# A two-layer attention kernel: first batch split by halves from PSUM, three normalisations moved to GpSimd, whole-fill maxima, a new order table

## The chip, the core and the metric

The kernel runs on one core of a Trainium2 chip. Time is device time in microseconds of one execution, the median of three runs. The profile is one further execution, recorded by the hardware.

## What is computed

```python
x = L0_attn_x                                        # (4, 1024, 128) f32
x = x + causal_attention(layernorm(x), W_qkv, W_out)  # 16 heads of 8
x = x + Re(ifft(fft(layernorm(x)) @ w_freq)) + bias
x = x + causal_attention(layernorm(x), Wq, Wk, Wv, Wu) + bu
x = x + top2_of_8_experts(layernorm(x), wg1, bg1, wg2, w_in, w_out)
```

## The kernel before

Each of the two attention layers is worked off as 16 groups: four heads of one of the four batches. There are 32 groups, and per group

- 18 `score` items: TensorE multiplies queries by keys into a pair of PSUM banks (L721, for diagonal blocks after a mask product, L718), and VectorE takes block maxima of the 1024 columns (L1416, `take_scores`). After the last one VectorE folds them (`low`, L1425), GpSimd casts the result into two bf16 rows (L1286, L1288), TensorE transposes these (`shift`, L730), VectorE copies (L1609) and SP writes them by DMA into `q_rows` (L609): the row maximum becomes two more rows of the product that follows.
- 36 `unit` items: the transposed scores again, now shifted, one bank each (L753); ScalarE takes their exponential (L1056); GpSimd zeroes what the causal mask forbids (L1306).
- 12 `values` items: four heads' products with the values (L776); then `copy` (ScalarE, L1104), `out` (TensorE L739, VectorE L1620 and L1622).

Precision is kept by splitting q and k into three bf16 parts (cast, subtract, cast, subtract), which are stored to DRAM and loaded again as rows of 48 (`rows`, L480 and L484, nine loads for each of two tiles per group). For batch 0 of layer 0 the steps are `part` items on ScalarE and VectorE (L1149, L1656, L1153, L1660); all later batches use `split` items on GpSimd. Only group 0's heads are stored first; the other heads' stores (`first_stores` a second time) follow group 0's loads.

Before its projections a batch is normalised: `stats` on VectorE (L1468, L1472), `rstd` (Newton steps, L523 to L534), `norm` (eight rows of 128), `turn` (transposes, L786). `on_vector` says which engine takes `rstd` and `norm`: VectorE for the first normalisation of layer 0 (s == 0) and one late case, GpSimd (L1324) otherwise.

Every engine follows one list, `ORDER`, in order; it is spelt by `LINES`, a letter for each item: u unit, r score, v values, H shift, O out, c copy, w rows, x everything else in the sequence of `steps_between`. TensorE, VectorE, ScalarE and GpSimd each take the items that are theirs and wait on semaphores for the others. SP takes the loads, the stores and the shifts' DMAs in the same order. Scores use two PSUM bank pairs in turn, units three single banks.

In the order before, batch 1's and batch 2's `stats` and `rstd` stand early in the head, and batch 1's turns and projections stand ahead of the first `score`.

Of the kernel before, what the change touches and what calls it, by code (L numbers as in the profile page):

```python
# [125 lines left out]
def masks_before(n, pb):  # L126
# [11 lines left out]
FULL, ROWS2, LOWER, DIAGONAL = range(4)  # L138
FILL_KIND = (FULL, FULL, FULL, FULL, ROWS2, ROWS2, LOWER, DIAGONAL, DIAGONAL)
# [6 lines left out]
    "xxxxxxxxxxxxxxxxxxxxxxxxxxxxwwwxxxxxxxxxxxrxxxxxxxrrrrrrrrrrrrrrrrrrrHrrr",  # L146
    "uuuruxxuruuruvuuxvuvruruxuvcruuxruruvuruxruuxrvuruuruvuruxHxuurrvuurxruuvruuw",
    "urvuvrxuruuvcruxOxuruuvruuxrxuruvuvxxuruurvcxuuruvxruuruxxxxxvuuvuuHuruvuuuuvuuuwvxvrvxcr",
    "uuruxOuruxruuvrxuruuxruurvxuvuruxxruurvcxxruurvuruuruvuruxxHuuvxxruruuvuruuvrxuruuw",
    "uruvuvxruruuvcxruuurvuOuruuvvruuuvcruruuvruruuvruuruvuruuuvHururuuvruuuwr",  # L150
    "uruvuvruruuvcruuurvuOuruuvvruuxruvcruxruvruruuvuruuxxuuuHvuurvuuuruvxuruuwr",
    "uuruuruuuruvruuurvuruvcxuruuvOxuruxruuvvruuruvcxxruruuvuruurvuuHuvruruuvuwr",
    "uuvruuruvuvruruuvcruuurvuOuruuvvruuuvcruruuvruruuvruuxxuuuvuuHruvuuuwvrrvvx",
    "uuruvcuruuruOuuruvrurxuuvurvuruuxvcrxruuvruuxxruvruruuvruuxruruvuHuuxrurxuvuruw",
    "uvruvuruuruvcruuxOxuruuvruurxxuruvuvruurxxruuvcruuruvuruxxHuuvxxruruuvuruuvrxuruuwv",
    "uruuvrxuuruvurxuurvcxruuvOuruxruvuvruuruvcuruuvruuxxuuuvuHuruvuuuvruruuvuwr",
    "uuvruvxuruuvcruuruOuuruvrxuruuvvuruuvcxrxruuvruuuvruruuvruuxruvHxuuurruuuruwvr",
    "uuruvvuruuvcruruuvOuruuvvruuuvcruruuvruuruvuruuruvuruuxxuuuHvuuruvuuwrvvxrvc",
    "uuruOuururuuvruuruvurxuuvruuruvcurxuxrvuruuvruurxxuvruruuxruvuHururuvuruxruw",
    "uvruvurxuuruvcruuxOxuruuvruurxxuruvuvruurxxruuvcruuruvuruxxHuuvxxruruuvuruuvrxuruuwv",  # L160
    "uruuvrxuuruvurxuurvcxruuvOuruxruvuvruuruvcuruuvruuxxuuuvuHuruvuuuvruruuvuwr",
    "uuvruvxuruuvcruuruOuuruvrxuruuvvuruuvcxrxruuvruuuvruruuvruuxruvHxuuurruuuruwvr",
    "uuruvvuruuvcruruuvOuruuvvruuuvcruruuvruuruvuruuruvuruuxxuuuHvuuruvuuwrvvxrvc",
    "uuruOuururuuvruuruvurxuuvruuruvcurxuxrvuruuvruurxxuvruruuxruvuHururuvuruxruw",
    "uvruvurxuuruvcruuxOxuruuvruurxxuruvuvruurxxruuvcruxxxxxruuruvurxuuvHuuvxruruxuvruruuvuwr",
    "uxruruuvuruvruuuvcruuruvOuruuvvruuuvcruruuvruuxxuuuvuHuruvuuuvruruuvuwr",
    "uuvruvxuruuvcruuruOuuruvrxuruuvvuruuvcxrxruuvruuuvruxxruruuvuruuvHuurxxuuurvuw",
    "uruvuvuuvcuuruvOuxruuvruvururuuurxvcuuruvruuxvruxruuvruxxruurxruurxuruvHuuuvruwrvvx",
    "urxxruuvcrxxOuruxxruxxruruvurxxuuvruvuruurvcxuurxuvrurxuxuruvurxHuuvruxxuuurvuuruuvxuuuwr",
    "uuruuuruuruvruuvruuuvcxruuruvOxuxruruvuvuruxruruuvcruuurvuvHuurruvuruuvruw",  # L170
    "uurvuruuruvuruvuruuvcruuruvOuruuvvruxruurxruuuvcruuxxuuuvuHuvurxuuvruruuwv",
    "uruuvruuruvuvrxuruuvcruuurvuOxuxruruvuvurxruuvcrxrruuvrvurxHuuxxxvuururvuuxxuuvruurxrxxxxxuw",
    "uuvvuuruvcuuruvuuuvuvxuOuruuvcruuxurvruuvxruuuruvruxruuuvruuruuruuuwvHvvxrrvc",
    "uuuOuruuruvxuruuruuruuruvxuvruuruvcxuruuvrxuruuvuruuvrxuruuvururuuuwvHvrxrvvcr",
    "uuuOuururxuuruvruxruuvruvuruuvcruuruvruuvruruuuvruxxuHuuvruruuuruvurxuw",
    "uvruvuruuruvcuruuruvOuxruuvvruuuvcxruruuvxruuruvurxuuvruruuuvruuruuuHvrurxuvvr",
# [1690 lines left out]
```

## Time and profile before

| | before |
|---|---|
| median of 3 runs | 1080.44 us (1079.07 to 1080.46) |
| span of the profiled execution | 1080.8 us |
| TensorE matmul busy | 1012.5 us, 94% |
| VectorE busy | 883.4 us, 82% |
| ScalarE busy | 764.9 us, 71% |
| GpSimd busy | 530.1 us, 49% |

The span is that of one execution, 0.4 us above the median. Busy time of TensorE contains waits, since matmuls are pipelined and their ends are modelled. Times in the rows count from the span's start.

### The profile page before, as it was taken

How to read it: one execution, taken by the hardware profiler on the slowest of the kernel's cores; microseconds unless marked ns; L12 is line 12 of the kernel's file. 1: busy time of each engine (PE TensorE's matmuls, PEld its weight loads, DVE VectorE, ACT ScalarE, POOL GpSimd, SP SyncE). 2: the span in 40 equal slices, each digit the busy share in tenths (PEclk: the TensorE clock that was granted, in tenths of full speed). 3: DMA queues.
4: the chain of work that ended last, by engine and by line, in shares of the span. 5: the costliest groups of instructions: out<-in, count | busy, mean ns of one | idle time of the engine just before them, and what ended most of it. 6: DMA issues, size and time to landing. Idle time of an engine off the chain costs nothing.

```text
span 1080.8 us, 26511 instructions
## 1 busy us (share of the span) xinstructions
PE 1012.5 (94%) x9529; PEld 481.8 (45%) x9529; DVE 883.4 (82%) x1367; ACT 764.9 (71%) x1435; POOL 530.1 (49%) x858
## 2 busy tenths in 40 slices
PE   4679899999999999999999999999989999899997
PEld 2324343434344444443444444444333433389876
DVE  7689888989888989889989888899989887264465
ACT  3128787777787878877778787787877778766621
POOL 3414453252653635635365367553476365360772
PEclk9659999989999999999999999999999999899999
DMA  4421242110232112211113111211111102256422
GB/s 122 131 74 32 79 139 64 32 29 27 88 110 62 35 58 66 64 57 32 31 31 89 32 32 31 90 31 32 38 41 54 38 31 56 77 157 177 125 70 81
DMA packets 62036, 71.43 MB, mean 66 GB/s; under 512 B 11760, under 2 KB 40432, under 8 KB 61808
## 3 DMA queue, kind: packets, MB, share of 16 engines
q1 hardware_dynamic: 57968, 62.69, 19.9%
q0 software_dynamic: 3072, 6.30, 2.0%
q8 instruction: 76, 1.25, 0.5%
q10 hardware_dynamic: 864, 0.74, 0.2%
q14 instruction: 56, 0.46, 0.1%
HBM read 47.14 MB, written 26.21 MB: 68 GB/s over the span
## 4 chain that ended last, share of the span: by engine, by line
PE 73%; DVE 12%; ACT 5%; issue 3%; DMA 2%; POOL 2%; SPq 1%; ACTq 1%; DVEq 0%; POOLq 0%
PE psum L776 23%; PE psum L753 14%; PE psum L721 11%; DVE block_max L1416 8%; ACT probs L1056 4%; PE psum L718 4%; PE psum L796 3%; PE psum L949 3%; PE psum L940 3%; PE psum L739 2%; PE psum L987 2%; PE psum L1000 2%; PE psum L807 2%; PE psum L786 2%; DMA q_rows<-shift_t 1%
## 5 line engine op out<-in xcount | busy, mean ns | idle before, releaser
L1056 ACT ACTIVATE probs<-psum 128x512 f32<-128x512 f32 x1152 | 613.3, 605 | 186.5 <-PE psum L753 184.7
L1416 DVE TENSOR_REDUCE block_max<-psum 128x8 f32<-128x1024 f32 x576 | 674.4, 1219 | 67.4 <-PE psum L721 62.9
L776 PE MATMUL psum<-probs,vg 128*32 128x512 f32 (+3 forms) x3072 | 328.2, 506 | 10.0 <-POOL probs L1306 6.3
L753 PE MATMUL psum<-q_rows,k_rows 50*128 50x512 bf16 (+3 forms) x1536 | 322.6, 330 | 11.5 <-ACT probs L1056 6.5
L1306 POOL TENSOR_SCALAR_AFFINE_SELECT probs<-probs 128x512 f32<-128x512 f32 (+1 forms) x320 | 173.1, 547 | 212.6 <-ACT probs L1056 206.2
L721 PE MATMUL psum<-k_rows,q_rows 48*128 48x128 bf16 (+2 forms) x2560 | 264.9, 267 | 11.4 <-DVE block_max L1416 9.3
L721 PEld LDWEIGHTS psum<-k_rows,q_rows 48*128 48x128 bf16 x2560 | 118.4, 96 | 149.4 <-issue 57.2
L753 PEld LDWEIGHTS psum<-q_rows,k_rows 50*128 50x128 bf16 x1536 | 104.1, 95 | 180.5 <-ACT probs L1056 137.3
L776 PEld LDWEIGHTS psum<-probs,vg 128*32 128x32 f32 x3072 | 63.5, 109 | 112.3 <-issue 69.6
L1286 POOL CAST shift<-low 128x32 bf16<-128x32 f32 x32 | 6.7, 209 | 200.2 <-DVE low L1425 200.2
L718 PE MATMUL psum<-mask 64*128 64x512 bf16 (+1 forms) x512 | 75.9, 339 | 1.7 <-DVE block_max L1416 1.5
L1324 POOL TENSOR_SCALAR xn<-x,mv,rstd 128x128 f32<-128x128 f32 x88 | 68.7, 794 | 0.1
L1104 ACT ACTIVATE out_t<-psum 128x512 f32<-128x512 f32 x64 | 39.3, 615 | 11.6 <-PE psum L776 11.6
L1391 POOL DMA_INDIRECT k_rows<-y_sorted,parts x24 | 24.5, 1019 | 38.0 <-DMA y_sorted<-probs 31.0
L796 PE MATMUL psum<-xn_t,w 128*128 128x512 f32 x64 | 38.7, 708 | 4.2 <-ACT xn_t L1056 3.0
L1184 ACT ACTIVATE probs<-psum 128x1024 f32<-128x1024 f32 x16 | 16.4, 1023 | 34.3 <-PE psum L940 34.3
L718 PEld LDWEIGHTS psum<-mask 64*128 64x128 bf16 x512 | 21.4, 96 | 38.8 <-DVE block_max L1416 19.3
L1272 POOL DMA_INDIRECT x_sorted<-qk,parts x32 | 31.7, 992 | 9.5 <-issue 6.8
L739 PE MATMUL psum<-const,out_t 128*128 128x128 f32 x256 | 34.5, 278 | 0.9 <-DVE block_max L1416 0.8
L739 PEld LDWEIGHTS psum<-const,out_t 128*128 128x128 f32 x256 | 27.8, 141 | 16.5 <-issue 13.1
L1083 ACT ACTIVATE probs<-w_out 128x256 f32 x64 | 26.5, 416 | 11.9 <-issue 11.7
L1717 DVE SCALAR_TENSOR_TENSOR x<-psum,probs,x 128x128 f32<-128x128 f32 x64 | 17.4, 344 | 19.5 <-PE psum L949 19.4
(183 smaller groups left out, 949.2 us busy)
## 6 DMA issues: line engine op xcount, KB each, us to landing
k_rows<-k_split SPq DMA_DIRECT2D x378, 32.0 KB
q_rows<-q_split SPq DMA_DIRECT2D x63, 96.0 KB
q_split<-parts SPq DMA_DIRECT2D x21, 256.0 KB
k_split<-parts SPq DMA_DIRECT2D x21, 256.0 KB
q_rows<-q_split SPq DMA_DIRECT2D x63, 64.0 KB
out_t<-in_L_ffn_w_in SPq DMA_DIRECT2D x26, 128.0 KB
x_sorted<-in_L_attn_x SPq DMA_DIRECT2D x2, 1280.0 KB, 6.0
q_rows<-x_sorted SPq DMA_DIRECT2D x5, 512.0 KB, 6.2
```

The lines of the kernel that those rows point to most:

```text
L718: nc.tensor.matmul(blocks[:, :, upper], m.mask[tile, j, :], m.mask[tile, 2 + j, upper].unsqueeze(1).broadcast_to([ROW_TILE, 4, P - ROW_TIL ...
L721: done = nc.tensor.matmul(m.psum[:, bank, col:col + w], m.q_rows[rows_of(e, False), buf, pair, i * P:(i + 1) * P], m.k_rows[rows_of(e, Fal ...
L739: done = nc.tensor.transpose(m.psum[:, bank + t // 4, t % 4 * P:(t % 4 + 1) * P], m.out_t[:, n % 2, t * P:(t + 1) * P], ident)
L753: done = nc.tensor.matmul(m.psum[:, bank, col:col + w], m.k_rows[rows_of(e, True), buf, pair, kb * P:(kb + 1) * P], m.q_rows[rows_of(e, Tr ...
L776: done = nc.tensor.matmul(m.psum[32 * hh:32 * hh + 32, OUT_BANK, q0 % BANK:q0 % BANK + w], m.vg[:, n % 2, kb, hh, :], m.probs[:, (n * len( ...
L796: done = nc.tensor.matmul(m.psum[:, bank, :], weight, m.xn_t[:, half * BANK:(half + 1) * BANK], start=True, stop=True)
L940: done = nc.tensor.matmul(m.psum[:, 2 * j + half, :], m.w_in[:, e, j * P:(j + 1) * P], m.xn_t_all[:, LATE, half * BANK:(half + 1) * BANK], ...
L1056: nc.scalar.activation(out, m.psum[rows, UNIT_AT[number % UNIT_DEPTH], 0:columns], function, **more).then_inc(bank_read, 1)
L1104: nc.scalar.activation(m.out_t[:, n % 2, half * BANK:(half + 1) * BANK], m.psum[:, OUT_BANK, :], ACT.Copy).then_inc(out_copied, 1)
L1306: nc.gpsimd.affine_select(out=tiles, in_=tiles, compare_op=ALU.is_ge, fill=0.0, base=0, pattern=pattern, channel_multiplier=-1).then_inc(m ...
L1324: done = nc.gpsimd.tensor_scalar(m.xn[:, t, :], m.x[:, n, :], m.mv[:, n, 0:1], m.rstd[:, n:n + 1], ALU.subtract, ALU.mult)
L1416: nc.vector.tensor_reduce(out, blocks, axis=AX.X, op=ALU.max).then_inc(ring_read, 1)
```

## The change

- Batch 0: the projections of q and k are made in halves of 512 tokens into four PSUM banks of their own (`first`), and the split reads PSUM: eight half steps on ScalarE and eight on VectorE, in a fixed interleaving (`FIRST_PARTS`). The stores of group 0's heads go part by part as soon as each part is whole; SP takes four, ScalarE two.
- `keep_busy` issues products of x into an unused bank: two when x has landed, three after the weights' transposes.
- `stats` of batches 1 to 3 stand where the batch's own preparation stands; `rstd` and `norm` of these batches go to GpSimd.
- Block maxima are taken over a whole run of blocks of one query row: a full fill gives two maxima instead of eight, and `low` folds 128 instead of 256 elements.
- `LINES` is new throughout. In the head `score` items of group 0 stand ahead of batch 1's turns and projections, which stand between them.

```diff
+MAXIMA = 4
...
 LINES = (
-    "xxxxxxxxxxxxxxxxxxxxxxxxxxxxwwwxxxxxxxxxxxrxxxxxxxrrrrrrrrrrrrrrrrrrrHrrr",
-    "uuuruxxuruuruvuuxvuvruruxuvcruuxruruvuruxruuxrvuruuruvuruxHxuurrvuurxruuvruuw",
...
+    "xxxxxxxxxxxxxxxxxxxxxxxxxxxxxxxw",
+    "xxxrrrrrxrrrxrxrrxrw",
+    "xxrxxrxxrw",
+    "rxxxrrrxHxxxxxrruuuuruxuurruuvuruuruuuxruuruvruuvvcxruurvxuurvuurrxxruurxuuxrvruuvHuurxruurvuuru",
...
+FIRST = ((0, 0), (1, 0), (0, 1), (1, 1))
+FIRST_PARTS = [("part",) + FIRST[i] + (step,) for i, step in
+               ((0, 0), (1, 0), (0, 1), (0, 2), (2, 0), (1, 1), (1, 2), (3, 0), (0, 3), (2, 1), (2, 2), (1, 3), (3, 1), (3, 2), (2, 3), (3, 3))]
+CASTS = {x[1:]: n + 1 for n, x in enumerate(x for x in FIRST_PARTS if x[3] % 2 == 0)}
+RESTS = {x[1:]: n + 1 for n, x in enumerate(x for x in FIRST_PARTS if x[3] % 2 == 1)}
+FIRST_BANK = {first: 4 + n for n, first in enumerate(FIRST)}
...
     steps = normalisation(2 * layer, b) + [("bias", 2, b)] * layer
-    if (layer, b) == (0, 0):
-        steps[4:4] = normalisation(0, 1)[:2]
-    elif layer == 0 and b < 3:
-        steps = steps[2:]
-        if b == 1:
-            steps[2:2] = normalisation(0, 2)[:2]
...
     if (layer, b) == (0, 0):
-        return steps + [q0, q1, k0, k1] + [("part", which, step) for step in range(4) for which in (0, 1)] + [v0, v1] + stores
+        return steps + [("first", which, half) for which, half in FIRST] + FIRST_PARTS + [v0, v1] + stores
...
 def on_vector(s, b):
 
-    return s == 0 or (s, b) == (3, B - 1)
+    return (s, b) in ((0, 0), (3, B - 1))
...
-        self.block_max = sb("block_max", [P, 2, PAIRS, 2, 2, 4, TT])
+        self.block_max = sb("block_max", [P, 2, PAIRS, 2, TT, MAXIMA])
...
                         if which == 0:
 
-                            sp.wait_ge(cast_made, past(3))
-                            sp.wait_ge(rest_made, past(3))
-                            first_stores(m, sp, 0, slice(0, GH), first_stored)
+                            for w in (0, 1):
+                                sp.wait_ge(cast_made, past(CASTS[w, 1, 0]))
+                                first_stores(m, sp, w, slice(0, GH), first_stored, (0,))
+                            sp.wait_ge(cast_made, past(CASTS[0, 1, 2]))
+                            first_stores(m, sp, 0, slice(0, GH), first_stored, (1,))
+                            sp.wait_ge(rest_made, past(RESTS[0, 1, 3]))
+                            first_stores(m, sp, 0, slice(0, GH), first_stored, (2,))
...
+            def keep_busy(products):
+
+                for _ in range(products):
+                    nc.tensor.matmul(m.psum[:, RING_PAIRS[1][1], :], m.x[:, 0, :], m.x[:, 0:4, :].rearrange("p t d -> p (t d)"),
+                                     start=True, stop=True)
+
             def first_weights():
 
+                pe.wait_ge(m.x_first, 16)
+                keep_busy(2)
                 pe.wait_ge(m.loaded, 2 * 16)
                 for n in range(3):
                     done = nc.tensor.transpose(m.psum[:, OUT_BANK, n * P:(n + 1) * P], m.raw[:, n, :], ident)
                 done.then_inc(m.made, 1)
+                keep_busy(3)
+
+            def first_project(item):
+                which, half = item[1:]
...
+                pe.wait_ge(bank_read, past(UNIT_AT_ORDER["turn", 0, 0, half] + 1))
+                nc.tensor.matmul(m.psum[:, FIRST_BANK[which, half], :], m.w[:, (Q0, K0)[which], :], m.xn_t[:, half * BANK:(half + 1) * BANK],
+                                 start=True, stop=True).then_inc(m.first_made, 1)
...
             def further_weights():
...
+                pe.wait_ge(rest_made, past(RESTS[1, 1, 1]))
...
                 elif kind == "part":
-                    which, step = item[1:]
+                    which, half, step = item[1:]
+                    cols = slice(half * BANK, (half + 1) * BANK)
                     if step == 0:
 
-                        act.wait_ge(bank_read, past(UNIT_AT_ORDER["project", 0, 0, which, 1] + 1))
-                        nc.scalar.activation(m.parts[:, which, 0, :], m.qk[:, which, :], ACT.Copy).then_inc(cast_made, 1)
+                        act.wait_ge(m.first_made, FIRST.index((which, half)) + 1)
+                        nc.scalar.activation(m.parts[:, which, 0, cols], m.psum[:, FIRST_BANK[which, half], :], ACT.Copy,
+                                             scale=(SCALE[0], 1.0)[which]).then_inc(cast_made, 1)
                     elif step == 2:
 
-                        act.wait_ge(rest_made, past(which + 1))
-                        nc.scalar.activation(m.parts[:, which, 1, :], m.qk[:, which, :], ACT.Copy).then_inc(cast_made, 1)
+                        act.wait_ge(rest_made, past(RESTS[which, half, 1]))
+                        nc.scalar.activation(m.parts[:, which, 1, cols], m.qk[:, which, cols], ACT.Copy).then_inc(cast_made, 1)
...
                 kind = FILL_KIND[f]
...
                 if kind == FULL:
-                    out = best[:, :, 1, FILLS[f][0][0] - 4, 4:8]
+                    out, blocks = best[:, :, first], scores
...
-                nc.vector.tensor_reduce(low, m.block_max[:, n % 2].rearrange("p h e a i k -> p (h e a i) k"), axis=AX.X, op=ALU.max,
+                nc.vector.tensor_reduce(low, m.block_max[:, n % 2].rearrange("p h e i k -> p (h e i) k"), axis=AX.X, op=ALU.max,
                                         negate=True).then_inc(max_step, 1)
...
                     if step == 1:
 
-                        dve.wait_ge(cast_made, past(which + 1))
-                        nc.vector.tensor_tensor(m.qk[:, which, :], m.qk[:, which, :], m.parts[:, which, 0, :], ALU.subtract).then_inc(rest_made, 1)
+                        dve.wait_ge(cast_made, past(CASTS[which, half, 0]))
+                        nc.vector.scalar_tensor_tensor(whole, m.psum[:, FIRST_BANK[which, half], :], (SCALE[0], 1.0)[which], m.parts[:, which, 0, cols],
+                                                       ALU.mult, ALU.subtract).then_inc(rest_made, 1)
                     elif step == 3:
 
-                        dve.wait_ge(cast_made, past(3 + which))
-                        nc.vector.tensor_tensor(m.parts[:, which, 2, :], m.qk[:, which, :], m.parts[:, which, 1, :],
-                                                ALU.subtract).then_inc(rest_made, 1)
-                        if which == 1:
+                        dve.wait_ge(cast_made, past(CASTS[which, half, 2]))
+                        nc.vector.tensor_tensor(m.parts[:, which, 2, cols], whole, m.parts[:, which, 1, cols], ALU.subtract).then_inc(rest_made, 1)
+                        if item == FIRST_PARTS[-1]:
                             further_weights()
```

## Rows read from the trace of the kernel before

**Rows 1.** The page: slices of TensorE and its clock, chain by engine.

```profile
PE   4679899999999999999999999999989999899997
...
PEclk9659999989999999999999999999999999899999
...
PE 73%; DVE 12%; ACT 5%; issue 3%; DMA 2%; POOL 2%; SPq 1%; ACTq 1%; DVEq 0%; POOLq 0%
```

**Rows 2.** Busy time by windows: us, engines with instruction counts, clock, DMA share, GB/s.

```profile
300.00:700.00 400.00, 392.34 (x3965) 167.29 (x3965) 358.32 (x462) 317.38 (x608) 209.15 (x369) 1.00 0.18 54
...
120.00:128.00 8.00, 5.89 (x45) 1.98 (x42) 7.42 (x37) 5.46 (x11) 3.13 (x6) 0.90 0.05 16
...
126.00:130.00 4.00, 3.60 (x26) 1.32 (x30) 3.48 (x8) 1.08 (x2) 1.33 (x3) 0.57 0.01 2
```

**Rows 3.** Timeline of the head, all engines: start us, length us, engine, line, operation.

```profile
4.85 1.65 DVE L1468 BATCH_NORM_STATS2 stats<-x 128x6 f32<-128x128 f32 x8 [4.85 <-DMA x<-in_L_attn_x]
...
13.43 5.47 PE L796 MATMUL psum<-xn_t,w 128*128 128x512 f32 x8
...
24.17 2.36 DVE L1660 TENSOR_TENSOR parts<-qk,parts 128x1024 bf16<-128x1024 f32 x2
...
32.77 2.13 ACTq L484 DMA_DIRECT2D k_rows<-k_split  x6
...
35.65 6.34 PE L796 MATMUL psum<-xn_t,w 128*128 128x512 f32 x8 [2.97 <-ACT xn_t L1056]
...
42.82 0.39 PE L721 MATMUL psum<-k_rows,q_rows 48*128 48x512 bf16 x2
...
51.76 10.28 DVE L1416 TENSOR_REDUCE block_max<-psum 128x8 f32<-128x1024 f32 x9 [0.22 <-PE psum L721]
...
64.65 0.42 DVE L1425 TENSOR_REDUCE low<-block_max 128x32 f32<-128x256 f32 x1
...
70.25 1.03 PE L753 MATMUL psum<-q_rows,k_rows 50*128 50x512 bf16 x3 [0.33 <-DMA q_rows<-shift_t]
```

**Rows 4.** Chain in order of time: start us, us, what.

```profile
28.01 3.58 DMA k_split<-parts
...
68.24 1.97 DMA q_rows<-shift_t
...
82.97 1.10 PE psum L796 x2
```

**Rows 5.** Instructions by form, VectorE and GpSimd: busy us, mean ns, idle before.

```profile
L1425 DVE TENSOR_REDUCE low<-block_max 128x32 f32<-128x256 f32 x32 | 13.4, 420 | 1.1
...
L1526 DVE TENSOR_REDUCE parts<-parts 128x16 f32<-128x128 f32 x1 | 0.3, 287 | 0.0
...
L1701 DVE TENSOR_TENSOR probs<-probs 128x512 f32<-128x512 f32 x1 | 0.7, 693 | 0.0
...
L1324 POOL TENSOR_SCALAR xn<-x,mv,rstd 128x128 f32<-128x128 f32 x88 | 68.7, 794 | 0.1
```

**Rows 6.** Timeline of VectorE, two stretches: start us, length us, line, operation.

```profile
29.38 2.13 DVE L1497 TENSOR_SCALAR xn<-x,mv,rstd 128x128 f32<-128x128 f32 x8
...
119.15 1.63 DVE L1468 BATCH_NORM_STATS2 stats<-x 128x6 f32<-128x128 f32 x8
...
125.24 2.98 DVE L1497 TENSOR_SCALAR xn<-x,mv,rstd 128x128 f32<-128x128 f32 x8
```

**Rows 7.** Timeline of the shift of group 27, all engines.

```profile
805.92 0.24 PE L730 MATMUL psum<-ident_bf,shift 128*64 128x128 bf16 x1
...
809.08 0.60 PE L753 MATMUL psum<-q_rows,k_rows 50*128 50x512 bf16 x3 [0.80 <-DMA q_rows<-shift_t]
```

**Rows 8.** Waits: who waited for whom, us in total, times, longest.

```profile
PEld psum L753 <- ACT probs L1056: 137.3, 246, 1.7
...
PEld psum L721 <- DVE block_max L1416: 55.1, 103, 1.7
...
PEld psum L776 <- POOL probs L1306: 26.3, 68, 1.6
```

More of the change, by code:

```diff
@@ L484, in load_rows, with first_stores @@
             engine.dma_start(m.k_rows[at:at + DH, g, :, :], src_k[e, part]).then_inc(rows_loaded[g], 16)
-def first_stores(m, engine, which, heads, done):
+def first_stores(m, engine, which, heads, done, parts=range(PARTS)):
     dest = (m.q_dram, m.k_dram)[which][0].rearrange("h r d (b t) -> r b h d t", b=B)
-    for part in range(PARTS):
+    for part in parts:
         engine.dma_start(dest[part, 0, heads], m.parts[heads.start * DH:heads.stop * DH, which, part, :]).then_inc(done, 16)
@@ L891, in _ @@
                     turn(item, m.att[:, b % 2])
+                elif kind == "first":
+                    first_project(item)
                 elif kind == "project":
-                    if item[1:] == (0, 0, 0, 0):
-                        pe.wait_ge(m.used, 1)
                     project(item)
@@ L1402, in take_scores @@
                 ends = slice(e, e + len(banks))
-                blocks = m.psum[:, bank:bank + len(banks), :].rearrange("p e (x c) -> p e x c", c=P)
-                best = m.block_max[:, n % 2, pair, ends]
-                kind = FILL_KIND[f]
+                scores = m.psum[:, bank:bank + len(banks), :]
+                best = m.block_max[:, n % 2, pair, ends].rearrange("p e i k -> p e (i k)")
+                kind, first = FILL_KIND[f], FILLS[f][0][0] * MAXIMA
                 if kind == FULL:
-                    out = best[:, :, 1, FILLS[f][0][0] - 4, 4:8]
+                    out, blocks = best[:, :, first], scores
+                elif kind == ROWS2:
+                    second = FILLS[f][1][0] * MAXIMA + 1
+                    out, blocks = best[:, :, first:second + 1:second - first], scores.rearrange("p e (x c) -> p e x c", c=2 * P)
                 elif kind == LOWER:
-                    out = best.rearrange("p e a i k -> p (e a) (i k)")[:, :, 8:27:18]
-                    blocks = blocks.rearrange("p e (a x) c -> p (e a) x c", a=2)
-                elif kind == ROWS2:
-                    out = best[:, :, :, FILLS[f][0][0], 0:2].rearrange("p e a k -> p (e a) k")
-                    blocks = blocks.rearrange("p e (a x) c -> p (e a) x c", a=2)
+                    out, blocks = best[:, :, first + 2::2 * MAXIMA], scores.rearrange("p e (x c) -> p e x c", c=P)
                 else:
-                    out = best[:, :, FILLS[f][0][0] // 4].rearrange("p e i k -> p e (i k)")[:, :, 0:28:9]
+                    out, blocks = best[:, :, first + 3:first + 4 * MAXIMA:MAXIMA], scores.rearrange("p e (x c) -> p e x c", c=P)
                 nc.vector.tensor_reduce(out, blocks, axis=AX.X, op=ALU.max).then_inc(ring_read, 1)
```

88 lines of the change are left out of this document (51 added, 37 removed).

## The prediction

> **What bounds the kernel now.** I read the page first: its forty slices and its chain by engine [rows 1]. The reader is to see that TensorE is full in all slices but the first three (4, 6 and 7 tenths), that 73% of the chain is TensorE, 12% VectorE and 5% ScalarE, and that the granted clock is low in slices 2 and 3 (6 and 5 tenths, that is mostly the 1.2 GHz level of the two). So there are two places to win: the head, up to the first `unit`, and the waits inside the full part. The windows view says how large the second is [rows 2]: from 300 to 700 us TensorE shows 392 of 400 us busy, VectorE 358, ScalarE 317, GpSimd 209. Busy hides waits, since a group needs about 27.4 us (from the first `unit` of group 0 at 70.25 to that of group 27 at 809.08, [rows 3, 7]) and VectorE is only 10% short of that. Third, the timeline and the chain of the first 70 us [rows 3, 4], from which the head is rebuilt below. Fourth, the waits [rows 8], for the order table.
>
> **Head, step by step.** Now: x lands at 4.85; batch 0's four projections run from 13.43 to 18.9; the split's last subtraction ends at 26.53; the last store lands at 31.59 (28.01 + 3.58); the nine row loads of each queue take until 34.90; TensorE works off batch 1's turns and projections from 35.65; the first score starts at 42.82; group 0's last reduction ends where `low` starts, 64.65; the first `unit` starts at 70.25 [rows 3, 4].
> After the change: `keep_busy` issues two products when x lands and three after the weights' turns, each a 128x512 f32 product like a projection: 1.6 us at the low level (6.34 / 4 in [rows 3]) and 1.1 at the high one [rows 4]. Two slow ones end at 8.2, the weights' turns, which queue behind them, at about 9.2, three products at 12.4 to 14.0, and the turn of batch 0, which waits behind them, is delayed by up to 2.5 us. Against that the four projections shrink from 5.47 to about 3.5. I take 17.5 for their end (17.1 to 21.2, now 18.9). The split is eight half operations on VectorE of 0.69 us, the 128x512 row of [rows 5], that start with the first cast at about 15.1; the last half needs its projection, cast, subtract, cast, subtract behind 17.5: 21.0, 5.5 us earlier than now. The stats and Newton steps of batch 1, which stand ahead of the split on VectorE now, are what moves out of its way. Six quarter stores in steps cost no more issues than now (six), but the last two stand behind ScalarE's two v evacuations: last issue 22.3, landing 25.9 by the 3.58 of [rows 4]. Row loads: 3.3 us of issue, to 29.2, then a landing of at least 1.97 (a shift's, [rows 4]) and at most 7.9 (34.90 to 42.82); I take 4, nearer the first, as twelve more transfers queue beside them: first score at 33.2 instead of 42.82 (31.2 to 37).
> Not all of the 9.6 us is kept. Batch 1's turns and projections stand between group 0's scores now. VectorE needs 18 x 1.14 = 20.6 us for these (10.28 / 9, [rows 3]); TensorE at the low level needs 4 x 1.6 + 4 x 1.1 for the moved items and about 13 for the scores (18 at 0.7: 0.4 to 0.6 for a full fill, over 1 with masks), 23.8, and 21 at the high one. I take 23.5: last reduction at 56.7 (64.65 now). One score instead of two lies before the shift, so the first `unit` starts 4.9 us later, 61.6, against 70.25: 8.6 us earlier. By then 21 scores are done instead of 23; 2 x 1.14 us if VectorE sets the pace, 0.8 if TensorE does: 1.6 given back. **Head: -7.0** (-9 to -2).
>
> **Batches 1 to 3 on GpSimd.** Statistics stay on VectorE. Newton steps and eight subtract-multiply rows go. In the trace that block for batch 3 held VectorE from 119.15 to 128.2: statistics, Newton steps and a norm of 2.98 us where the undisturbed one takes 2.13 [rows 6]. TensorE was busy for 5.89 of 8 us there and ran at 0.57 of the clock from 126 to 130 [rows 2]: 2.1 us idle and 1.7 lost to the low level. Statistics alone take about 2.9, so most of it goes: **-3.5** (-5 to 0). Batch 2's norm lies where VectorE waits for scores anyway (nothing), batch 1's is in the head. GpSimd takes 8 x 0.79 = 6.35 [rows 5] for each batch and fourteen Newton instructions (in no term of the sum: the `values` behind the masks next to them stand far enough back); what queues behind them are the masks, the value copies and the shift's two casts, and behind the masks the `values` products. The new table puts batch 2's halves where no mask is due, but batch 3's two halves stand ahead of the last mask of group 1: 6.35 us against 16 TensorE items of 0.39 us (27.4 / 70.7 items in a group), 6.2: **+0.5** (0 to +3).
> On this the trace and a page part. The row's 0.79 is 3.0 times VectorE's 0.267 (2.13 / 8) [rows 5, 6]. The Trainium skill (GPSIMD Engine Reference, 4.1 Engine selection) sends elementwise work to VectorE, calling GpSimd about 2 times slower for two inputs and near line rate for one; by that factor of 2 a batch's norm would cost 4.3 us and the +0.5 would be 0, so the sum hardly moves; the rule's advice, to keep it on VectorE, would give the -3.5 back. The trace's row decides the price.
>
> **Whole-fill maxima.** `take_scores` still reads 1024 elements: 576 reductions keep their 1.14 us, since time goes by what is read (256 to 32 takes 0.420, 128 to 16 takes 0.287, [rows 5]). Only `low` shrinks, from 256 to 128 read: 32 x 0.133 = 4.3 us of VectorE, on the path only where the shift is awaited: **-1** (-4.3 to 0).
>
> **Order table.** From the two tables, counted, after the first `unit`: a score directly behind a score 36 times instead of 8; three units in a row 91 instead of 83; a `values` piece stands 15.7 TensorE items behind its last unit instead of 11.8; the first `unit` of a group 11.0 items behind its shift instead of 14.5 (nine or fewer in 8 groups, now in 4). Prices: a wait of score for VectorE averages 55.1 / 103 = 0.53 us, of unit for ScalarE 137.3 / 246 = 0.56, and `values` waits for masks sum to 26.3 [rows 8]. Shift to first unit takes at least 3.16 us (805.92 to 809.08, [rows 7]), 8 items, plus up to 1.14 for a reduction in front. So against the table: 28 x 0.53 = 15, 8 x 0.56 = 4.5, and some 6 for short shifts, 26 in all; for it: most of 26.3 and the like, up to -20. These ends nearly cancel and no row weighs them together: **0** (-20 to +26).
> **Tail.** After the last score 40 units remain instead of 44, at ScalarE's pace of 0.52 us (317 / 608, nearly all exps, [rows 2]), one more `values` piece after the last unit: **-1** (-2 to +1).
>
> Sum: -7.0 - 3.5 + 0.5 - 1 + 0 - 1 = -12.0 against the profiled span of 1080.8, which is 0.4 above the median of 1080.44: 1068.8 in that execution, 1068.5 as a median.
>
> **Rivals.** One, slower: the table makes TensorE wait for VectorE. TensorE is in order, and a score behind a score needs the bank pair that VectorE is still reading. 28 more such places at 0.53 us give +15: 1083.5. It decides from 0.43 us a place (12.0 / 28). For it: VectorE is at 90% already [rows 2]; against: the same pairs leave longer gaps elsewhere. Two, the head is mostly lost: row loads land at 37 and TensorE, at the low level, sets the pace of group 0; the first `unit` gains 4, 2 after the scores owed, and the -3.5 halves: 1075 to 1078, say 1076. For it: the clock digit 5 in the third slice [rows 1]; against: more TensorE work is packed there than now. Three, the table wins: the longer distance of `values` removes the mask waits, -20: 1048.5. That the maxima do not speed the reductions, whatever their name says, is in the sum already.
>
> **Chances.** Forecast, 1061 to 1073: 0.45. Table wins, below 1061: 0.17. Head mostly lost, 1073 to 1082: 0.18, of which 0.10 within 0.2% of now (a measurement of this kernel can tell about 0.2%, 2 us, from no change). Slower: 0.20. So faster 0.70, same 0.10, slower 0.20. The range leaves out the ends of the table's bounds: 1048 to 1086.
>
> **What would show it.** The changed kernel's first score near 33 and first `unit` near 62; no VectorE block of 9 us near 120 and no clock dip there; `low` near 0.29 us, the reductions unchanged at 1.22; GpSimd's norms 24 rows more at 0.79. Wrong, if the first `unit` comes after 66, if TensorE's waits for VectorE pass 75 us in sum, or if the middle groups take under 26.5 or over 27.5 us each.

## The result and the profile after

The changed kernel takes **1020.13 us** (median of four runs, 1019.8 to 1021.5) beside 1079.76 for the kernel before on the same chip: ratio 0.9456, 95% interval 0.9444 to 0.9468. The forecast was 1068.5, in a range of 1048 to 1086: right in sign, wrong by 48 us and by the range. The profiled execution spans 1018.0 us, against 1080.8.

First the page of the changed kernel: busy time by engine, slices of TensorE and its clock, the chain.

```profile
PE 972.8 (96%) x9539; PEld 473.3 (46%) x9539; DVE 860.6 (85%) x1305; ACT 763.6 (75%) x1435; POOL 558.6 (55%) x924
...
PE   6679999999999999999999999999999999989997
...
PEclk9679999999999999999999999999999999999999
...
PE 75%; DVE 17%; issue 3%; ACT 3%; DMA 1%; ACTq 0%; POOL 0%; DVEq 0%; SPq 0%; POOLq 0%
```

Beside [rows 1], TensorE's first slice rose from 4 to 6 tenths and the clock's third from 5 to 7, while its second stays at 6; in the chain VectorE went from 12% to 17%, ScalarE from 5% to 3%, GpSimd from 2% to 0%. Then the groups: line, engine, operation, busy us and mean ns, idle before it.

```profile
L1454 DVE TENSOR_REDUCE block_max<-psum 128x2 f32<-128x1024 f32 (+2 forms) x576 | 671.8, 1219 | 46.5 <-PE psum L738 42.6
...
L770 PE MATMUL psum<-q_rows,k_rows 50*128 50x512 bf16 (+3 forms) x1536 | 282.5, 329 | 4.8 <-DMA q_rows<-shift_t 2.0
...
L1363 POOL TENSOR_SCALAR xn<-x,mv,rstd 128x128 f32<-128x128 f32 x112 | 87.9, 798 | 0.7
```

And by form, the smaller `low`, 0.286 us for 0.420 in [rows 5]:

```profile
L1463 DVE TENSOR_REDUCE low<-block_max 128x32 f32<-128x128 f32 x32 | 9.1, 286 | 1.1
```

The reductions take 1.22 us as before and `low` what the prediction gave it; GpSimd has 24 norms more, at 0.80. The same number of units (1536 matmuls) has a TensorE busy time of 282.5 us, though; it was 322.6 in the kernel before, at the same mean of 0.33 for one:

```profile
L753 PE MATMUL psum<-q_rows,k_rows 50*128 50x512 bf16 (+3 forms) x1536 | 322.6, 330 | 11.5 <-ACT probs L1056 6.5
```

Busy time counts a stretch in which two units run once, so units overlap one another more now: a first sign that TensorE packs the same work closer. The windows view of the full stretch, to hold against [rows 2] (us, engines with instruction counts, clock):

```profile
300.00:700.00 400.00, 395.91 (x4156) 171.53 (x4153) 373.19 (x495) 333.65 (x635) 213.19 (x387) 1.00 0.18 51
```

The reader is to see the counts. TensorE's busy time rose by 0.9% (392.34 to 395.91), its instructions by 4.8% (3965 to 4156), ScalarE's by 4.4% (608 to 635). TensorE looked full in both kernels, but one did more in the same time.

Last, the waits, beside [rows 8] (us in total, times, longest):

```profile
PEld psum L770 <- ACT probs L1092: 149.2, 274, 1.7
...
PEld psum L738 <- DVE block_max L1454: 58.4, 111, 1.8
...
PEld psum L793 <- POOL probs L1345: 16.3, 44, 1.0
```

Nothing here shows a gain of 60 us: waits for the masks fell by 10, those for ScalarE rose by 12, those for VectorE by 3. The other side of the same view does, the two engines' waits for TensorE, for units, for scores and for the products of `out` (`rden`); first before, then after:

```profile
ACT probs L1056 <- PE psum L753: 184.7, 284, 26.0
...
DVE block_max L1416 <- PE psum L721: 62.9, 121, 6.4
...
DVE rden L1620 <- PE psum L739: 18.3, 26, 1.3
```

```profile
ACT probs L1092 <- PE psum L770: 120.7, 265, 7.5
...
DVE block_max L1454 <- PE psum L738: 42.6, 82, 6.0
...
DVE rden L1658 <- PE psum L756: 5.2, 7, 2.9
```

ScalarE waits 64 us less for units, and VectorE 33 less for scores and `out` together.

### The profile page after: what moved, and what is told of

Read it like the earlier page. It is cut to its first block, busy times and chain, and to the rows that moved or that the text cites. A ratio compares the mean times of both kernels' runs of the same rounds, so it can differ in the third digit from the quotient of the medians.

```text
span 1018.0 us, 26530 instructions
## 1 busy us (share of the span) xinstructions
PE 972.8 (96%) x9539; PEld 473.3 (46%) x9539; DVE 860.6 (85%) x1305; ACT 763.6 (75%) x1435; POOL 558.6 (55%) x924
## 4 chain that ended last, share of the span: by engine, by line
PE 75%; DVE 17%; issue 3%; ACT 3%; DMA 1%; ACTq 0%; POOL 0%; DVEq 0%; SPq 0%; POOLq 0%
PE psum L793 22%; PE psum L770 14%; PE psum L738 12%; DVE block_max L1454 11%; PE psum L735 3%; PE psum L813 3%; PE psum L985 3%; PE psum L756 3%; PE psum L976 3%; PE psum L1023 3%; PE psum L824 2%; PE psum L803 2%; PE psum L1036 2%; ACT probs L1092 2%; DVE stats L1506 2%
## 5 line engine op out<-in xcount | busy, mean ns | idle before, releaser
L1454 DVE TENSOR_REDUCE block_max<-psum 128x2 f32<-128x1024 f32 (+2 forms) x576 | 671.8, 1219 | 46.5 <-PE psum L738 42.6
L1092 ACT ACTIVATE probs<-psum 128x512 f32<-128x512 f32 x1152 | 609.9, 602 | 123.7 <-PE psum L770 120.7
L793 PE MATMUL psum<-probs,vg 128*32 128x512 f32 (+3 forms) x3072 | 316.7, 497 | 1.4 <-ACT out_t L1140 0.4
L770 PE MATMUL psum<-q_rows,k_rows 50*128 50x512 bf16 (+3 forms) x1536 | 282.5, 329 | 4.8 <-DMA q_rows<-shift_t 2.0
L738 PE MATMUL psum<-k_rows,q_rows 48*128 48x128 bf16 (+2 forms) x2560 | 248.9, 263 | 14.5 <-DMA k_rows<-k_split 8.3
L770 PEld LDWEIGHTS psum<-q_rows,k_rows 50*128 50x128 bf16 x1536 | 90.4, 94 | 188.0 <-ACT probs L1092 149.2
L738 PEld LDWEIGHTS psum<-k_rows,q_rows 48*128 48x128 bf16 x2560 | 114.0, 94 | 132.9 <-DVE block_max L1454 58.4
L1363 POOL TENSOR_SCALAR xn<-x,mv,rstd 128x128 f32<-128x128 f32 x112 | 87.9, 798 | 0.7
L735 PE MATMUL psum<-mask 64*128 64x512 bf16 (+1 forms) x512 | 71.0, 328 | 2.5 <-DVE block_max L1454 1.8
L1119 ACT ACTIVATE probs<-w_out 128x256 f32 x64 | 26.5, 416 | 11.9 <-issue 11.7
L1092 ACT ACTIVATE xn_t<-psum 128x512 f32<-128x512 f32 x24 | 14.2, 602 | 25.4 <-PE psum L803 25.3
```

The lines of the kernel that those rows point to most:

```text
L735: nc.tensor.matmul(blocks[:, :, upper], m.mask[tile, j, :], m.mask[tile, 2 + j, upper].unsqueeze(1).broadcast_to([ROW_TILE, 4, P - ROW_TIL ...
L738: done = nc.tensor.matmul(m.psum[:, bank, col:col + w], m.q_rows[rows_of(e, False), buf, pair, i * P:(i + 1) * P], m.k_rows[rows_of(e, Fal ...
L770: done = nc.tensor.matmul(m.psum[:, bank, col:col + w], m.k_rows[rows_of(e, True), buf, pair, kb * P:(kb + 1) * P], m.q_rows[rows_of(e, Tr ...
L793: done = nc.tensor.matmul(m.psum[32 * hh:32 * hh + 32, OUT_BANK, q0 % BANK:q0 % BANK + w], m.vg[:, n % 2, kb, hh, :], m.probs[:, (n * len( ...
L1092: nc.scalar.activation(out, m.psum[rows, UNIT_AT[number % UNIT_DEPTH], 0:columns], function, **more).then_inc(bank_read, 1)
L1363: done = nc.gpsimd.tensor_scalar(m.xn[:, t, :], m.x[:, n, :], m.mv[:, n, 0:1], m.rstd[:, n:n + 1], ALU.subtract, ALU.mult)
```

## Four kernels: table and code apart

I cut the spans at the first exponential of groups 0, 4 and 31 (my reading of ScalarE's timeline); the table is given here for all runs and used below.

```
us of the profiled span      to group 0   0 to 4   4 to 31   31 to end   span
before                           70.9     115.2     728.4      166.3    1080.8
after                            59.1     104.8     690.9      163.1    1018.0
e1_table_alone                   66.3     114.9     693.6      164.0    1038.8
e2_code_alone                    66.6     130.5     725.8      166.6    1089.5
e5_norms_on_vector               60.7     114.4     691.0      164.0    1030.1
e6_old_table_norms_on_vector     69.3     114.5     728.1      166.3    1078.2
e3_late_values                   70.3     134.5     788.7      161.2    1154.7
e4_early_values                  67.8     125.9     809.3      164.8    1167.8
e7_merge_near_values             59.4     108.8     720.3      164.5    1052.9
e8_merge_all_values              61.5     112.5     758.8      166.2    1099.0
e9_split_values                  60.3     106.2     698.2      165.0    1029.8
e10_no_keep_busy                 61.5     104.7     690.9      161.8    1018.9
e11_scores_ahead_of_values       61.1     105.0     695.2      161.5    1022.9
e12_bunched_scores               60.1     106.4     709.3      163.1    1038.9
e13_old_table_merged_values      71.4     115.1     748.9      167.2    1102.6
```

Each row is one execution: in e1, e3 and e6 it was 3.5 to 5 us longer than the median of the kernel's runs, in the others within 1.1. The first column scatters too: e7, e8, e9, e11 and e12 have the changed kernel's code and its table up to the first units, and reach group 0 at 59.4 to 61.5, against its 59.1.

**Theories.** T1: the new order table gave most of it, and the middle groups are its place. Its rival T2: the code did (VectorE relieved, the split from PSUM), and the table only follows.

**e1_table_alone**: old code, new table, with the plain order of the preparation steps that goes with it.

```diff
-        steps[4:4] = normalisation(0, 1)[:2]
...
-    "xxxxxxxxxxxxxxxxxxxxxxxxxxxxwwwxxxxxxxxxxxrxxxxxxxrrrrrrrrrrrrrrrrrrrHrrr",
+    "xxxxxxxxxxxxxxxxxxxxxxxw",
+    "xxxrrrrrxrrrxrxrrxrw",
...
```

> The kernel before with nothing of the change but the order table and the plain order of the preparation steps that goes with it (eight steps fewer in its first line, since the first batch keeps its eight whole-width parts). The norms of batches 1 to 3 stay on VectorE, `low` stays at 0.42 us, the first split is the old one. Theory T1 (the table's spacing gave the gain of the groups): groups 0 to 31 take 25.7 to 26.1 us each instead of 27.2, and the time is 1025 to 1040 us, short of the changed kernel only by the head, some 7 to 12 us, and by `low`, 32 x 0.13 = 4 us. Rival T2 (the relieved VectorE and the split gave it, and the table only follows them): groups stay near 27 us and the time is 1065 to 1080 us, as the prediction's zero for the table would have it.

Measured: 1037.02 us, ratio 0.9598 [0.957, 0.9627]. Its window from 300 to 700 us and TensorE's three waits:

```profile
300.00:700.00 400.00, 395.74 (x4177) 170.12 (x4171) 373.06 (x478) 333.50 (x635) 214.35 (x387) 1.00 0.19 54
```

```profile
PEld psum L757 <- ACT probs L1060: 151.8, 278, 1.7
...
PEld psum L725 <- DVE block_max L1420: 60.2, 113, 1.8
...
PEld psum L780 <- POOL probs L1310: 13.7, 39, 1.0
```

**e2_code_alone**: new code, old table.

```diff
+        steps[4:4] = normalisation(0, 1)[:2]
...
-    "xxxxxxxxxxxxxxxxxxxxxxxxxxxxxxxw",
+    "xxxxxxxxxxxxxxxxxxxxxxxxxxxxxxxxxxxxwwwxxxxxxxxxxxrxxxxxxxrrrrrrrrrrrrrrrrrrrHrrr",
...
```

> The changed kernel with the table of the kernel before (eight steps more in its first line for the sixteen half parts, and the early statistics of batches 1 and 2 as before); the split from PSUM, the matmuls that keep TensorE busy, the norms on GpSimd and the new layout of the maxima stay. This is the sum of the prediction without the table's term. T1: 1066 to 1073 us, near the 1068.5 us of the prediction. T2: 1020 to 1040 us.

Measured: 1091.18 us, ratio 1.0107 [1.0073, 1.014]: slower than the kernel before, which neither theory had. T1 holds, T2 falls; the code with the old table even loses 11 us. All of that loss lies in groups 0 to 4 (130.5 against 115.2). Waits of that kernel from 100 to 143 us, and GpSimd's timeline in it:

```profile
PE psum L789 <- POOL probs L1341: 10.9, 2, 9.8
...
125.77 6.24 POOL L1359 TENSOR_SCALAR xn<-x,mv,rstd 128x128 f32<-128x128 f32 x8
131.97 1.38 POOL L1341 TENSOR_SCALAR_AFFINE_SELECT probs<-probs 128x256 f32<-128x256 f32 x3
```

The Newton steps of batch 3 start on GpSimd at 121.6, its norm ends at 132.0, and three masks come only then; TensorE idled 9.8 us in one piece ahead of the value products behind them. This is the kind of wait that the prediction priced at 0.5 under the new table; 4.2 of the 10.4 us are Newton steps, which it had in no term.

**e5_norms_on_vector and e6_old_table_norms_on_vector**: the norms of batches 1 to 3 back on VectorE, under the new and under the old table.

```diff
-    return (s, b) in ((0, 0), (3, B - 1))
+    return s == 0 or (s, b) == (3, B - 1)
```

> The changed kernel (1020.1 us) with the norms of batches 1 to 3 back on VectorE, 24 of 0.27 us instead of 24 of 0.79 us on GpSimd. The prediction had 3.5 us of gain in that part, less 0.5 for masks behind norms: 1023 us, with masks never late. The other theory, from the run of the old table with the new code: norms on GpSimd cost more than they give, because the masks of groups 1 and 2 stand behind them, and without them the time is 1010 to 1019 us.

Measured: 1032.04 us, 0.9549 [0.9528, 0.957].

> The kernel of run e2_code_alone (new code, old table, 1091.2 us) with the norms of batches 1 to 3 back on VectorE. If the 43 us of group 1 in that run (29.7 to 31.6 us before) are due to GpSimd's norms, which lie ahead of the masks in its queue, group 1 falls to 30 to 33 us and the time is 1070 to 1078 us. If they are due to the order of the preparation, or to the head, it stays at 1086 to 1092 us.

Measured: 1076.40 us, 0.9974 [0.9955, 0.9993]; group 1 takes 31.4 us again instead of 42.8, group 0 29.2 instead of 33.8. So the same edit is worth 14.8 us of loss under the old table (1091.2 - 1076.4) and 11.9 us of gain under the new one (1032.0 - 1020.1): the expectation that it costs there too was wrong. The windows of groups 0 and 1 show where it comes from, first with the norms on VectorE (e5), then in the changed kernel:

```profile
61.00:92.00 31.00, 28.61 (x241) 10.17 (x241) 29.25 (x46) 22.04 (x42) 7.77 (x15) 0.83 0.16 50
92.00:120.00 28.00, 24.77 (x250) 11.61 (x248) 25.64 (x56) 21.54 (x42) 17.42 (x20) 0.93 0.32 93
```

```profile
60.00:87.00 27.00, 26.77 (x238) 10.12 (x237) 23.97 (x23) 21.22 (x41) 16.28 (x37) 0.89 0.17 49
87.00:111.00 24.00, 23.89 (x254) 11.06 (x250) 23.03 (x39) 21.69 (x42) 18.88 (x32) 1.00 0.36 106
```

For nearly the same number of TensorE instructions, VectorE is busy 54.9 of 59 us with the norms on it and 47.0 of 51 without; TensorE idles 5.6 us there and 0.3 here, and the granted clock is 0.83 and 0.93 instead of 0.89 and 1.00, so more of the time with the norms went at the 1.2 GHz level of the two.

The kernels put the sum together, by medians, some from different chips (on its own chip e1 stands 41.7 us below before's 1078.72): before to e1, the table under the old code, -42.8; e1 to e5, the head and the maxima, -5.0; e5 to after, the norms, -11.9. Under the old table the head and the maxima gave -3.4 (e6).

## What in the table gives 35 us between groups 4 and 31

In that stretch e1, e5 and after agree within 3 us (693.6, 691.0, 690.9), and so do before, e2 and e6 (728.4, 725.8, 728.1): there it is the table alone, -35 to -37.

The timeline of the changed kernel shows what TensorE's order costs (start us, length us):

```profile
402.07 0.39 PE L770 MATMUL psum<-q_rows,k_rows 50*128 50x512 bf16 x1
402.07 0.60 PE L738 MATMUL psum<-k_rows,q_rows 48*128 48x512 bf16 x2
402.30 0.38 PE L770 MATMUL psum<-q_rows,k_rows 50*128 50x512 bf16 x1
402.61 1.06 PE L793 MATMUL psum<-probs,vg 128*32 128x512 f32 x8
```

A unit and a score, each on part of the array's rows, start together and run side by side; the value products, on all 128 rows, start 0.31 us behind a unit of 0.38, when it is nearly done. I took the interval between the starts of each two successive TensorE instructions from the first unit of group 4 to that of group 30, and as its undisturbed size the lower quartile over eleven kernels for the same kinds and shape. An entry from a unit into value products takes 0.28 us so, one from a score 0.245, the way out 0.42, a further piece within a run 0.33, a step between units and scores some 0.05. The first two are means over widths: in the same traces the lower quartile behind a product of 512 columns is 0.307 from either, and behind one of 256 it is 0.197 from either; the way out takes 0.525 behind 512 columns and 0.311 behind 256. What is above the quartile I call waiting. Both are estimates: the split hangs on which intervals are taken as alike, and the quartile may hold some waiting itself.

```
us in groups 4 to 30            runs of value products   undisturbed   waiting    sum
before                                   293                403.2       297.5    701.0
e1_table_alone                           266                378.8       288.4    667.7
after                                    266                378.9       285.8    665.2
e3_late_values                           277                391.8       363.8    756.4
e4_early_values                          295                391.7       384.4    776.5
e7_merge_near_values                     217                362.2       327.8    690.6
e8_merge_all_values                      152                338.9       389.6    729.5
e9_split_values                          285                384.8       286.8    672.1
e11_scores_ahead_of_values               266                375.0       293.5    669.0
e12_bunched_scores                       266                376.3       303.0    679.9
e13_old_table_merged_values              254                390.0       331.2    721.5
```

By this the new table (before to e1) wins 24 us in cheaper steps and 9 in waits. Sorted by other marks of the two instructions (the kinds alone, the width of the second, the widths of both), the same intervals of before and after give 20 to 35 of 36 us to the steps: that steps are the larger part is safe, the figures are not. The runs below put both to the test. They were the answer to a first pair of theories that fell:

**e3_late_values and e4_early_values.** V: the values come late enough (the mechanism of the prediction's third rival). S: scores and steps are spread more evenly. e3 is the old table with the letters v, c and O (values, copies, `out`) at their new places among the units, in 29 of 32 groups, e4 the new table with them at their old ones; the other letters keep theirs. One stretch of each:

```diff
-...uuvruruuvruuxruvHxuuurruuuruw...
+...vuruOruuruuxruHxuvuuvrruuvuru...   e3
-...vruuOuurxruuruuvruuvHruurvuu...
+...rruvuuurvxruuruvuruuHruuruur...    e4
```

> The kernel before with one feature of the new table alone: the attention-value products, the copies of their results and the `out` steps stand at the places that the new table gives them among the units (4 TensorE items later on average for the values, some 30 later for `out`), in 29 of the 32 groups; scores, shifts, loads and preparation steps stay where the old table has them. Theory V (the values come late enough that nothing of the masks and probabilities is still open): the waits of the value products for GpSimd, 26.3 us before, fall under 5 us, and the time is 1040 to 1052 us. Theory S (the even spread of scores and preparation steps among the units gives the gain): those waits fall too but return as waits elsewhere, and the time is 1068 to 1080 us.

> The kernel of run e1_table_alone (old code, new table, 1037.0 us) with value products, copies and `out` steps put back to their old places among the units, in all groups; scores, shifts, loads and preparation steps stay at their new places. Theory V: the waits of the value products for GpSimd come back (20 us or more) and the time is 1062 to 1080 us. Theory S: 1037 to 1047 us.

Measured: 1151.53 us (1.0653 [1.0631, 1.0674]) and 1169.89 us (1.0845 [1.0813, 1.0876]), far slower than either table. Neither theory foresaw it. Each of the two mixes one table's values with the other's scores and spoils the spacing of both, so they can't say which half carries the gain; they show that the halves of an order fit each other. The mask waits did not even go away in e3 (weight loads of the value products, then the two engines that feed on TensorE):

```profile
PEld psum L779 <- POOL probs L1309: 22.9, 37, 3.2
...
ACT probs L1059 <- PE psum L756: 236.8, 301, 25.9
...
DVE block_max L1419 <- PE psum L724: 142.6, 187, 5.9
```

ScalarE waited 236.8 us for units and VectorE 142.6 for scores, 184.7 and 62.9 in the kernel before. I read this as TensorE giving each of them work in bursts.

So two new theories. W: what TensorE pays for changing to value products and back; the number of runs is what counts. E: evenness, since each stretch without units or scores lets ScalarE or VectorE run dry, and a burst afterwards finds its banks taken.

**e7_merge_near_values and e8_merge_all_values**: in the changed kernel, value products of one half moved back to the next one, up to four steps or any number.

```diff
-...vcuxruurvuurvruuOuur...
+...vcuxruuruurvvruuOuur...
```

> The changed kernel (1020.1 us) with 74 `values` steps moved back by up to four TensorE steps in the table, so that each stands directly ahead of the next value product of its half: 258 separate runs of value products instead of 324. Theory W (switches): in the traces units and scores start some 0.05 us behind each other, whatever their order, while a run of value products costs about 0.28 us to enter from a unit and 0.42 us to leave, and a second piece in the same run 0.33 us; fewer runs are what the new table won. Then 66 runs fewer give up to 66 x 0.38 = 25 us and the time is 995 to 1010 us. Theory E (evenness): two pieces in a row keep TensorE from units and scores for over 1 us, ScalarE and VectorE run dry, and the time is 1020 to 1060 us.

Measured: 1055.71 us, 0.9777 [0.9753, 0.9801].

> The same with all pairs of pieces within a half merged however far apart they stand: 186 runs instead of 324. Theory W without any starvation: 138 x 0.38 = 52 us less, 968 to 990 us. Theory E: 1040 us or more. Both true: the time of run e7_merge_near_values is better than this one and than 1020 us.

Measured: 1100.55 us, 1.0179 [1.0155, 1.0203]. Both by E: by the estimate, fewer runs took 17 and 40 us off the undisturbed steps, but waiting grew by 42 and 104. In e7, VectorE's and ScalarE's waits for TensorE, 42.6 and 120.7 in the changed kernel:

```profile
ACT probs L1092 <- PE psum L770: 154.3, 242, 7.6
...
DVE block_max L1454 <- PE psum L738: 70.7, 123, 6.2
```

**e9_split_values**: the other direction, 29 pairs pulled apart.

```diff
-...uuxuuuHvvuuxruvuurvr...
+...uuxuuuHvuuxvruvuurvr...
```

> The changed kernel with 29 adjacent pairs of value products pulled apart, the second one moved back by three TensorE steps: 353 runs instead of 324. Theory W: 29 x 0.38 = 11 us more, 1028 to 1036 us. Theory E: more even, so 1012 to 1022 us.

Measured: 1030.94 us, 0.9535 [0.9508, 0.9563], 10.8 more than the changed kernel, where W said 11. In the stretch of the table above it is 6.9, 5.9 of it in undisturbed steps; the rest lies outside, 1.2 us of it ahead of group 0, which is scatter. So switches do cost, where the spacing hardly changes.

**e11_scores_ahead_of_values and e12_bunched_scores**: no run of value products is added or removed.

```diff
-...uurvuurxruvuuruvuu...
+...uurvuurxurvuuurvuu...   e11, 53 places
-...uuOuurxruuruuvruuvH...
+...uuOuurxrruuuuvruuvH...  e12, 57 places
```

> The changed kernel with 53 places of the table where a score, a unit and a value product follow each other turned into unit, score, value product; nothing else moves, the number of runs stays. In the traces of groups 4 to 30 the first value product starts 0.245 us behind a score and 0.284 us behind a unit when nothing holds it, so theory W gives 53 x 0.04 = 2 us of gain at most: 1016 to 1020 us. Theory E (every disturbance of the spacing costs): 1021 us or more.

Measured: 1024.62 us, 0.9496 [0.9483, 0.9509].

> The changed kernel with 57 scores moved ahead of the one or two units before them, so that they stand directly behind the score before; no value product is passed or moved and the number of runs stays at 324. Units and scores follow each other within some 0.05 us in any order, so by theory W alone nothing changes: 1017 to 1023 us. Theory E (a second score finds its bank pair taken, since one reduction takes 1.22 us and there are two pairs): up to 57 x 0.6 = 34 us more, 1030 to 1055 us.

Measured: 1041.32 us, 0.9649 [0.9634, 0.9665]. Both by E: in e11, 4.5 us slower than the changed kernel, waiting grew by 8 us by the estimate, twice what the cheaper entries took off; in e12 57 bunched scores cost 21 us, with not a run more.

**e13_old_table_merged_values**: the edit of e7 in the old table, 61 merges.

```diff
-...vcxrxruuvruuuvruruuvr...
+...vcxrxruuruuuvvruruuvr...
```

> The kernel before (1079.8 us), old code and old table, with 61 value products moved back by up to four TensorE steps so that each stands directly ahead of the next piece of its half: 314 runs instead of 359, fewer than the changed kernel's 324; units, scores and all else keep their order. Theory W (the number of runs is what the new table won): 45 x 0.38 = 17 us of gain, 1060 to 1068 us. Theory E (only together with an even spacing): no gain, 1080 us or, with the 0.5 us that each merge cost in run e7_merge_near_values, up to 1110 us.

Measured: 1104.98 us, 1.0239 [1.0222, 1.0257]. Fewer runs than in the changed kernel, and 25 us slower than before: W alone gives nothing. The windows of e13 and of the changed kernel differ in what the engines got done, not in how full TensorE looks:

```profile
300.00:700.00 400.00, 386.96 (x3826) 164.65 (x3828) 343.87 (x431) 304.23 (x583) 204.09 (x354) 1.00 0.18 50
```

**What follows.** Both costs are real, and they pull against each other: runs apart cost switches (e9), runs together cost waits (e7, e8, e13), and unevenness costs waits without any switch (e12). The new table has 27 runs fewer in groups 4 to 30 than the old one, and enters 157 of them instead of 206 behind a product of 512 columns, with no more waiting; none of the eight edits reaches that. That the table alone gives the 35 us is shown (e1, e2); how much of them is the one and how much the other rests on the estimate above (24 and 9 of 33). No run shows it by itself, and which places of the table carry it stays open; VectorE's 13 us less of waits for `out`, whose steps the new table puts later, were not tried apart from the values.

## The head

**e10_no_keep_busy**:

```diff
                 pe.wait_ge(m.x_first, 16)
-                keep_busy(2)
...
                 done.then_inc(m.made, 1)
-                keep_busy(3)
```

> The changed kernel without the five products of `keep_busy` ahead of the first projections. In the changed kernel the turns of batch 0 were not late, and the eight matmuls of the four first projections took 3.60 us at 0.592 us each (5.47 us for the four before). If the keep-busy products bought that, each projection goes back to about 1.37 us, the split and the first score come 1.5 to 2 us later and the time is 1021 to 1024 us. If they bought nothing, 1018 to 1021 us.

Measured: 1021.11 us, 0.945 [0.9427, 0.9473]; the changed kernel beside its own runs of before has 0.9456, so no difference can be told. Its timeline, then that of the changed kernel:

```profile
13.43 5.59 PE L880 MATMUL psum<-xn_t,w 128*128 128x512 f32 x8
...
33.39 1.04 PE L738 MATMUL psum<-k_rows,q_rows 48*128 48x512 bf16 x4 [8.95 <-DMA k_rows<-k_split]
```

```profile
11.63 0.66 PE L803 MATMUL psum<-const,xn 128*128 128x128 f32 x4 [0.19 <-DVE xn L1535]
...
13.14 3.60 PE L882 MATMUL psum<-xn_t,w 128*128 128x512 f32 x8
...
30.97 1.04 PE L738 MATMUL psum<-k_rows,q_rows 48*128 48x512 bf16 x4 [8.30 <-DMA k_rows<-k_split]
...
54.21 0.28 DVE L1463 TENSOR_REDUCE low<-block_max 128x32 f32<-128x128 f32 x1
...
58.51 1.03 PE L770 MATMUL psum<-q_rows,k_rows 50*128 50x512 bf16 x3 [2.00 <-DMA q_rows<-shift_t]
```

The projections take 3.60 instead of 5.59 us. That much is shown: they take 3.60 to 3.67 us in all nine kernels with the early products and 4.61 to 5.72 in all six without. The first score comes 2.4 us sooner in this pair and group 0 too (59.1, 61.5), but most of this is not shown: in the five kernels with the same head (e7, e8, e9, e11, e12) the first score starts anywhere from 30.72 to 32.80, against 33.39 in e10. At the end of the two profiled executions 0.9 us of lead is left.

## Why the prediction was wrong, point by point

- **The order table, 0 (-20 to +26).** This step failed. It measured -42.8 under the old code, some 35 of it between groups 4 and 31. I bounded the gain by one class of waits, the mask waits of 26.3 in [rows 8], and set waits per place (28 x 0.53) against it. But a weight load's wait is no time of TensorE's, which is at work beside it: the waits of [rows 8] sum to 219 us in a kernel whose TensorE idles for 68 in all (1080.8 - 1012.5), and in e1 they sum to 226 while its time is 42 us shorter. The bound should have come from the engine with the least slack: VectorE at 358 and ScalarE at 317 of 400 us [rows 2] leave up to 10% of the middle groups, over 70 us, to a better order; this one took half of that. The prediction says itself that "busy hides waits" and that VectorE is only 10% short, and then put no term on it. The first rival's ground, more scores behind a score, was seen (waits for VectorE 55.1 to 58.4) and decided nothing; the third had the right sign with the wrong mechanism: more than half of the mask waits are still there (16.3 of 26.3).
- **TensorE "392 of 400 busy".** The prediction said that busy hides waits and looked for no better measure. The instructions in a window were the number to read: 3965 before, 4156 after.
- **Norms on GpSimd, -3.5 + 0.5.** Mechanism right, size wrong: -11.9. I counted VectorE's block for batch 3 and called batch 2's free and batch 1's part of the head. Under the new table the norms on VectorE cost in all of groups 0 to 2 (e5 against after: 31.4 and 28.1 us, 27.9 and 23.5, 31.9 and 30.0), 9.6 us in sum; the 1.6 ahead of group 0 are no more than the scatter there. The price per norm was right, 0.798 us against VectorE's 0.267 [rows 6]. The Trainium skill (GPSIMD Engine Reference, 4.1 Engine selection) sends elementwise work to VectorE; e5 follows that and is 11.9 us slower, e6 follows it under the old table and is 14.8 faster: here it depended on the table.
- **The masks behind the norms, 0 to +3.** The place was right and the price was the table's: 10.9 us of wait for TensorE under the old table (e2), none under the new one, where only weight loads wait for that mask, 0.8 us at most. The new table and this edit belong together: the edit gains 11.9 us with the table and loses 14.8 without.
- **The head, -7.0 (-9 to -2).** First score 30.97 (33.2 forecast), `low` 54.21 (56.7), first unit 58.51 (61.6), so 11.7 us earlier than before, beyond the range. Of 11.8 us at group 0, e1 gives 4.6 to the table, e5 5.6 to the code and after 1.6 to the norms, each from one execution and the last within the scatter. The turn of batch 0, which I delayed by up to 2.5 us behind `keep_busy`, started at 11.63, on the heels of its own norm: the three products behind the weights ended at 11.44 (8.70 + 2.74), not at 12.4 to 14.0. The 1.6 us "given back" do not show: e1 and e6 keep the lead that they have at group 0 through group 4.
- **Maxima, -1.** `low` 0.286 as said, reductions 1.22 as said. Between groups 4 and 31 the code without the norms (e6 against before, e5 against e1) is worth 0.3 and 2.6 us, and `low` can be no more than part of that.
- **Tail, -1.** 31 to the end: -3.2, of which the table has -2.3 (e1).
- The mark that I set for being wrong, middle groups under 26.5 us, came true: (690.9 / 27) = 25.6.

## What to carry to other kernels

When several engines feed each other in a fixed order, bound a new order by the slack of the second busiest engine, and compare kernels by instructions done in a window, not by how busy the fullest engine looks. Price the switches between kinds of work as well as the waits, and expect an edit of a tuned order to trade one for the other: eight hand-made edits of these two tables lost 4 to 133 us. What an edit is worth that moves work to another engine's queue can hang on the order around it (here -11.9 or +14.8 us); try it with the order that it will live in.

## What the runs showed of the hardware that I had not expected

- bf16 matmuls on 48 to 50 rows of the array overlap so well with their neighbours that a step between units and scores costs TensorE some 0.05 us, by the lower quartile of the intervals; by the same quartile a full-height fp32 product starts 0.197 us behind one of 256 columns and 0.307 behind one of 512, whether that is a unit or a score.
- The granted clock reads 1.00 from 5 to 20 us with and without the early products, although the same eight projection matmuls take 3.60 and 5.59 us (after and e10). The column alone did not show the pace of the first matmuls; their durations did:

```profile
5.00:20.00 15.00, 14.04 (x54) 7.96 (x55) 14.15 (x53) 6.65 (x13) 6.49 (x7) 1.00 0.61 169
...
20.00:30.00 10.00, 2.06 (x13) 1.57 (x12) 4.38 (x26) 0.42 (x1) 3.02 (x14) 0.59 0.41 127
```

- In the same view the clock falls to 0.59 in the ten us after, when TensorE was busy for 2.06; in e10 (3.59 busy) it was still at 0.88, and 0.50 in both from 30 to 40. That can't be put down to the early products: in e7, e8, e9, e11 and e12, which have them, the same ten us read 0.71 to 0.85 with TensorE busy for 1.62 to 2.63. The place of the fall differs from one execution to the next.
- A whole-fill reduction takes 1.22 us whether it writes 2, 4 or 8 values a row.
